# A transformer block on one core: the feed-forward input's scaling, rounding and clips at other slots of the turn

**Profiler page.** The page is one execution under the profiler, slowest core; times in us unless marked ns, Lnnn a source line. Parts: engine busy times, 40 slices in busy tenths (PEclk is TensorE's granted clock), DMA queues, the critical chain, the costliest instruction groups (busy, mean ns, idle before and its releaser), DMA issues.

```text
span 685.6 us, 13588 instructions
## 1 busy us (share of the span) xinstructions
PE 596.5 (87%) x4808; PEld 324.9 (47%) x4808; DVE 501.5 (73%) x1245; ACT 444.5 (65%) x894; POOL 467.3 (68%) x657
## 2 busy tenths in 40 slices
PE   1459999999999999898989999899989899998861
PEld 0224455555455555455555555455555555454330
DVE  3167767797888888787978888787878797877123
ACT  2203767776768686777767686767767686767741
POOL 7421766768687777767686877677676867757632
PEclk9995999999999999999999999999999999999985
DMA  6323040404122231404041221314041311200100
GB/s 155 90 68 102 9 123 3 130 18 111 37 74 69 48 87 31 119 18 130 18 113 35 75 68 44 93 25 123 20 119 29 92 40 46 78 12 18 33 16 15
DMA packets 83892, 43.48 MB, mean 63 GB/s; under 512 B 30672, under 2 KB 83728, under 8 KB 83728
## 3 DMA queue, kind: packets, MB, share of 16 engines
q1 hardware_dynamic: 82752, 42.34, 23.7%
q10 hardware_dynamic: 1072, 0.27, 0.2%
HBM read 8.66 MB, written 4.19 MB: 19 GB/s over the span
## 4 chain that ended last, share of the span: by engine, by line
PE 32%; POOL 25%; ACT 19%; issue 9%; SPq 9%; DMA 3%; DVE 2%; POOLq 0%; ACTq 0%; DVEq 0%
POOL probs L810 13%; ACT probs L533 12%; PE pv_ps L397 12%; PE max_ps L422 8%; PE score_ps L375 5%; SPq L285 4%; POOL ln L779 3%; ACT z L559 3%; DMA q_rows<-m_parts 3%; SPq L313 2%; POOL kf L844 2%; PE aux_ps L406 1%; PE score_ps L378 1%; POOL k L842 1%; ACT xn L567 1%
## 5 line engine op out<-in xcount | busy, mean ns | idle before, releaser
L620 DVE TENSOR_REDUCE neg_max<-max_ps 128x1 f32<-128x352 f32 (+15 forms) x768 | 374.6, 525 | 121.6 <-PE max_ps L422 119.2
L533 ACT ACTIVATE probs<-score_ps 128x512 f32<-128x512 f32 x640 | 344.3, 603 | 85.0 <-PE score_ps L375 65.4
L810 POOL TENSOR_SCALAR_AFFINE_SELECT probs<-probs 128x512 f32<-128x512 f32 x256 | 284.2, 1123 | 149.4 <-ACT probs L533 149.1
L422 PE MATMUL max_ps<-k_max,q_rows 104*128 104x32 bf16 (+15 forms) x1024 | 243.9, 304 | 17.9 <-DVE neg_max L620 10.7
L422 PEld LDWEIGHTS max_ps<-k_max,q_rows 104*128 104x128 bf16 x1024 | 122.5, 149 | 136.3 <-DVE neg_max L620 82.1
L397 PE MATMUL pv_ps<-probs,v_ones 128*32 128x512 f32 (+3 forms) x2048 | 180.4, 448 | 7.4 <-ACT y_raw L538 4.5
L375 PE MATMUL score_ps<-q_rows,k_rows 107*128 107x512 bf16 x256 | 89.6, 392 | 21.4 <-ACT probs L533 17.8
L397 PEld LDWEIGHTS pv_ps<-probs,v_ones 128*32 128x32 f32 x2048 | 47.9, 109 | 73.7 <-issue 59.2
L378 PE MATMUL score_ps<-q_rows,k_rows 107*128 107x384 bf16 x256 | 78.0, 332 | 0.3 <-ACT probs L533 0.3
L559 ACT ACTIVATE z<-x,ln 128x128 f32<-128x128 f32 x64 | 26.4, 482 | 59.9 <-POOL ln L818 59.9
L379 PE MATMUL score_ps<-q_rows,k_rows 107*128 107x128 bf16 x256 | 56.2, 220 | 0.0
(11 more groups left out here) (86 smaller groups left out, 553.2 us busy)
## 6 DMA issues: line engine op xcount, KB each, us to landing
q_rows<-q SPq DMA_DIRECT2D x144, 128.0 KB
xa<-in_L_attn_x_dram SPq DMA_DIRECT2D x16, 256.0 KB, 4.8
xr<-in_L_attn_x_dram SPq DMA_DIRECT2D x64, 64.0 KB, 2.6
out_dram<-o_sb SPq DMA_DIRECT2D x64, 64.0 KB, 2.1
k_max<-kf SPq DMA_DIRECT2D x16, 144.0 KB
k_max<-kf SPq DMA_DIRECT2D x16, 108.0 KB
q_rows<-one_hot SPq DMA_DIRECT2D x3, 512.0 KB, 6.7
q_rows<-m_parts SPq DMA_DIRECT2D x96, 8.0 KB, 2.6
```

Of the source, the lines that this page charges most:

```text
L422: s = pe.matmul(max_ps[:, k % 3, n * width:n * width + width], half[:, i:8 * T:NTILE], k_max[ring][0:K_MAX, n64, PAIR * second:PAIR * seco ...
L533: act.activation(probs[kind][:, 512 * n:512 * n + 512], score_ps[:, (ring + chunk) % 3], ACT.Exp, scale=SCALE).then_inc(exp_done, 1)
L620: dve.tensor_reduce(neg_max[:, p, tiles[0]:tiles[0] + n], src, AX_X, ALU.max, negate=True).then_inc(max_done, 1)
L810: pool.affine_select(out=v, in_=v, compare_op=ALU.is_ge, fill=0.0, base=0, pattern=[[0, 4], [1, TQ], [TQ, 8]], channel_multiplier=-1).then ...
```

**Timings so far.**

| | before |
|---|---|
| median of 3 runs | 688.29 us (686.21 to 690.42) |
| the profiled execution: time | 687.28 us |
| the profiled execution: span | 685.6 us |
| mean granted TensorE clock | 0.963 |
| busy share of the span: PE, PEld, DVE, ACT, POOL | 87%, 47%, 73%, 65%, 68% |
| chain that ended last, by engine | PE 32%, POOL 25%, ACT 19%, issue 9% |

**Reference program.**

```python
def _layernorm(x, eps=1e-05):
    return (x - mean(x)) / sqrt(var(x) + eps)

def attn(x, Wc_down, Wq_up, Wkv_up, Wc_proj):          # x: 16 x 512 x 128
    latent = x @ Wc_down
    q = (latent @ Wq_up).reshape(16, 512, 16, 8)
    kv = latent @ Wkv_up
    k, v = kv[..., :8], kv[..., 8:]
    att = einsum('bthd,bsd->bhts', q, k) / sqrt(8)
    att = softmax(where(causal, att, -inf))
    return einsum('bhts,bsd->bthd', att, v).reshape(16, 512, 128) @ Wc_proj

def ffn(x, ternary_weight, bias, act_scale):
    scale = maximum(act_scale, 1e-05)
    x_int = clip(round(x / scale), -127, 127)
    return einsum('bsi,oi->bso', x_int * scale, ternary_weight - 1) + bias

x = x + attn(_layernorm(x), ...)
x = x + ffn(_layernorm(x), ...)
```

**Change tried.** On ScalarE the four scalings z move from the end of slot 6 into slot 7: two after the slot's first two exponentials, two after the last two. The four scalings xn of the next sequence move from slots 7 and 8 (two after each) to the end of slot 8 and the start of slot 9. On VectorE the statistics of the second layernorm stand one at each place of slot 5 (before: two at each of the first two), the moments at (6, 0) instead of (5, 2), the clips at (8, 3) and (9, 1) instead of (8, 2) and (9, 0), xq at (9, 3) instead of (9, 2). Places (5, 1) and (9, 3) have no reduction of their own. On GpSimd `normalise2` stands at the head of slot 6 instead of the end of slot 5, `round_z` at the head of slot 8 instead of the end of slot 7, and the addition x1b in slot 9 instead of slot 8. No instruction is added or taken away.

```diff
 def exps(b, ring, unit):
...
                     ACT.Exp, scale=SCALE).then_inc(exp_done, 1)
+                    yield
+            def scale_input(it):
+                wait(act, z_rounded, it - 3)
+                wait(act, ln2_step, (it - 2) * 5)
+                for n in range(NT):
+                    act.activation(z[:, n, :], x1[:, n, :], ACT.Identity,
+                                   bias=ln2[:, 3, n:n + 1], scale=ln2[:, 4, n:n + 1]).then_inc(z_done, 1)
+                    yield
+            def scale_rows(it, ring, blocks):
+                if not isinstance(it, int) or it >= 0:
+                    wait(act, aux_filled, aux_use(it - 1, "Qtr") + 1)
+                wait(act, ln1_step, (it + 2) * 4)
+                for n in blocks:
+                    act.activation(xn[:, n, :], xa[:, (ring + 1) % RING, n, :], ACT.Identity,
+                                   bias=ln1[:, 3, n:n + 1], scale=ln1[:, 2, n:n + 1]).then_inc(xn_done, 1)
...
 # ScalarE, in turn()
+                    steps, extra = iter(()), iter(())
                     if slot < B_FROM and b:
-                        exps(it - 2, (ring - 2) % RING, UNITS - B_FROM + slot)
+                        steps = exps(it - 2, (ring - 2) % RING, UNITS - B_FROM + slot)
                     if slot >= B_FROM and m:
-                        exps(it - 1, (ring - 1) % RING, slot - B_FROM)
+                        steps = exps(it - 1, (ring - 1) % RING, slot - B_FROM)
+                    if slot == 7 and c:
+                        extra = scale_input(it)
+                    if slot == 9 and on(it, has_next):
+                        scale_rows(it, ring, (2, 3))
+                    for some in (steps, extra, steps, extra):
+                        next(some, None)
+                        next(some, None)
...
-                    if slot == 6 and c:
...
-                                           bias=ln2[:, 3, n:n + 1], scale=ln2[:, 4, n:n + 1]).then_inc(z_done, 1)
-                    if slot in (7, 8) and on(it, has_next):
...
-                        for n in ((0, 1), (2, 3))[slot - 7]:
...
+                    if slot == 8 and on(it, has_next):
+                        scale_rows(it, ring, (0, 1))
...
 # VectorE, in turn()
-                        stats(x1, st2, range(0, 2), ln2_stats)
-                    if at == (5, 1) and c:
-                        stats(x1, st2, range(2, NT), ln2_stats)
-                    if at == (5, 2) and c:
+                    if at[0] == 5 and c:
+                        stats(x1, st2, [at[1]], ln2_stats)
+                    if at == (6, 0) and c:
                         moments(st2, mv2, it - 3, ln2_stats, ln2_aggr)
...
-                    if at == (8, 2) and c:
+                    if at == (8, 3) and c:
                         wait(dve, z_rounded, it - 2)
...
-                    if at == (9, 0) and c:
+                    if at == (9, 1) and c:
...
-                    if at == (9, 2) and c:
+                    if at == (9, 3) and c:
                         wait(dve, clipped, (it - 2) * 2)
...
 # GpSimd, in turn()
+                    if slot == 6 and c:
+                        normalise2(it - 3)
                     if slot == 6 and m:
                         split_maxima(it, it - 1, 0)
+                    if slot == 8 and c:
...
+                        round_z(it - 3)
                     if slot < B_FROM and b:
                         select_causal(it - 2, UNITS - B_FROM + slot)
...
-                    if slot == 5 and c:
-                        normalise2(it - 3)
-                    if slot == 7 and c:
...
-                        round_z(it - 3)
-                    if slot == 8 and c:
+                    if slot == 9 and c:
                         pool.tensor_tensor(x1b[:, :, :], x1[:, :, :],
```

More of the change, by code:

```diff
@@ L553, in turn @@
                         act.copy(yT[:, :], aux_ps[:, :]).then_inc(aux_free, 1)
-                    if slot == 6 and c:
[L556 to L559, removed]
-                                           bias=ln2[:, 3, n:n + 1], scale=ln2[:, 4, n:n + 1]).then_inc(z_done, 1)
-                    if slot in (7, 8) and on(it, has_next):
-                        if not isinstance(it, int) or it >= 0:
-                            wait(act, aux_filled, aux_use(it - 1, "Qtr") + 1)
-                        wait(act, ln1_step, (it + 2) * 4)
-                        for n in ((0, 1), (2, 3))[slot - 7]:
-                            act.activation(xn[:, n, :], xa[:, (ring + 1) % RING, n, :], ACT.Identity,
-                                           bias=ln1[:, 3, n:n + 1], scale=ln1[:, 2, n:n + 1]).then_inc(xn_done, 1)
+                    if slot == 8 and on(it, has_next):
+                        scale_rows(it, ring, (0, 1))
                     if slot == 9 and on(it, has_next):
@@ L831, in turn @@
                         split_maxima(it, it - 2, 1)
+                    if slot == 6 and c:
+                        normalise2(it - 3)
                     if slot == 6 and m:
                         split_maxima(it, it - 1, 0)
+                    if slot == 8 and c:
+                        if not isinstance(it, int) or it > 3:
+                            wait(pool, aux_free, aux_use(it - 1, "Cffn") + 1)
+                        round_z(it - 3)
                     if slot < B_FROM and b:
@@ L859, in turn @@
                         pool.wait_ge(part_moved, 32)
-                    if slot == 5 and c:
-                        normalise2(it - 3)
-                    if slot == 7 and c:
-                        if not isinstance(it, int) or it > 3:
-                            wait(pool, aux_free, aux_use(it - 1, "Cffn") + 1)
-                        round_z(it - 3)
-                    if slot == 8 and c:
+                    if slot == 9 and c:
                         pool.tensor_tensor(x1b[:, :, :], x1[:, :, :],
```

**Predicted.** The prediction took TensorE to bound the turns, with its largest gap where ScalarE stands still. It counted 1.0 us in each of 13 full turns, 688.3 - 13 = 675 us, with a range of 667 to 686 us.

**Effect.** Change in run time: -2.9%.

The changed kernel took 668.8 us (median; 665.7 to 671.1) against 688.2 us, a ratio of 0.971 (95% interval 0.9683 to 0.9736): 19.4 us faster. Measured once more later it took 669.8 us against 687.9 us, 0.9757 (0.9722 to 0.9791). The forecast was 675 us with a range of 667 to 686 us.

A forecast was written before the change was run, and what follows sets the result against it.

The forecast's parts named there:

- The main cause: End of slot 6: ScalarE waits for GpSimd's ln before the scalings z, 59.9 us in 16 turns.
- The gap: Slot 7: the fourth score tile comes 1.36 us late in the turn shown; the change closes this TensorE gap.
- 1.0 us in each of 13 full turns: From 354 to 364 ScalarE limits (8.46 us of work) and starts about 1.0 us earlier, not 1.4: 13 us saved.
- A term that was put at nothing: New VectorE and GpSimd places: GpSimd's order up to ln stays, moments arrive in time, xq adds no wait; no gain counted.
- still be there in time: The second layernorm's moments on VectorE, some reductions later, should still arrive in time for GpSimd's ln.
- shouldn't wait longer: Slot 10: its transposes shouldn't wait longer, since xq keeps its order against the reductions at its new place.
- The way to the other side: Late moments make ln, rest of slot 7, xn and clips slip: 1 us more in 13 turns, about 701 us; slower 0.10.

**Why the prediction was right, and where its sum was off.**

The change took 19.4 us off a kernel of 688.2 us. **The main cause** was named: ScalarE stood still behind slot 6, waiting for GpSimd's ln, with the exponentials of slot 7 queued behind the scalings z. With that wait alone taken away (z scaled by constants, at its old place) the kernel took 670.1 us instead of 687.9 us, 17.8 us less (some 2.8 us of that at the kernel's two ends, which the change doesn't touch). With ScalarE's list alone changed it took 674.6 us, 13.3 us less, and once more 676.6 us, 11.2 us less; with VectorE's and GpSimd's lists alone it took 687.2 us, which is no change that the measurement can tell.

**The gap.** The forecast said that most of ScalarE's wait costs nothing and that TensorE pays only 1.36 us a turn, at the fourth score tile of slot 7. The trace agrees in part. The wait fell from 59.9 to 11.9 us over the kernel, the gap went to zero, and a quiet turn (measured from one yT copy on ScalarE to the next, with neither a late transfer nor a fall of the clock in it) went from 37.72 to 36.20 us, 1.52 us less. But the 17.8 us that TensorE waited for exponentials were not 1.36 us in each of 12 full turns: nine full turns had 1.36 us each, 12.2 us together, three had a stretch at the lower TensorE clock in the gap's place (a mean clock of 0.95 to 0.96 over the turn), and the other 5.6 us lay in the three turns behind them.

**The step that was mis-sized** is "1.0 us in each of 13 full turns". It held that ScalarE, which starts its stretch of slots 7 to 9 about 1.0 us earlier and has 8.5 us of work there, sets the pace. With only z moved into slot 7, that is about what came: 36.80 us a quiet turn, 0.92 us less than before. The forecast overlooked the other half of ScalarE's move: with the scalings xn moved out of slot 7 as well, the exponentials of slot 8 come sooner and the quiet turn is 36.16 us, a further 0.64 us, so a turn was worth 1.52 us and not 1.0. It also left out the end: there are 12 full turns, not 13, and the last turns with a feed-forward part, in which ScalarE waited 3.1 us each for ln too, brought 5.2 us more (from one yT copy to the next 35.24, 33.50 and 25.78 us before, 34.37, 31.90 and 23.05 us after; part of the last difference is the clock, which had a mean of 0.93 there before and 1.00 after).

**What was given back.** 12 quiet turns would save 18.2 us; the two profiles show 12.5 us over these turns (454.7 to 442.2 us). Of the changed kernel's turns some are longer than 36.20 us by 7.8 us in all, of the kernel before by 2.1 us. Two things make up most of that. The row maxima travel by three small transfers that land 2.1 to 6.1 us after issue, and the first scores of slot 10 wait for them: 5.1 us over the 12 turns, where it was 1.8 us before. TensorE now reaches slot 10 earlier, and the transfers are issued no sooner: in a turn of each profile the scores start 18.4 us behind the yT copy in place of 19.6 us, the transfers 12.9 us behind it in both. And a stretch of about 3.4 us at the lower TensorE clock (1.2 in place of 2.4 GHz) costs 1.5 us, where before it vanished in the gap.

**A term that was put at nothing is not nothing.** The forecast saw in the new places on VectorE and GpSimd only a risk (the moments would "still be there in time", xq "shouldn't wait longer"). Both held: the moments end 1.1 us before GpSimd starts on ln, and the transposes of xq don't wait in a full turn. But on top of ScalarE's list these places are worth 6.8 us (669.8 against 676.6 us, side by side), though either one alone adds nothing measurable to ScalarE's (674.7 us with VectorE's list, 673.6 us with GpSimd's) and no quiet turn gets shorter. The difference goes with the clock: in this pair the executions of the whole change had a mean of 0.970, those of ScalarE's list alone 0.957, and the profile of ScalarE's list alone has five full turns with a stretch at the lower clock, that of the whole change none. What in the two lists does that was not found, so the cause of these 6.8 us is not shown.

**The way to the other side**, moments that arrive late so that z slips behind slot 7, did not occur: z waits 0.28 us for ln in a full turn.

**What to carry to other kernels.**

Where an in-order engine waits for a small result, look at what stands in its queue behind the wait, and put ready work ahead of it; then price the gain at the next engine's gap, not at the wait's length, and look for what else stands in the newly full stretch (here xn, 0.64 us a turn). Slack hides disturbances: a kernel from which a regular gap has been taken feels late transfers and clock falls that cost nothing before, so compare quiet turns and disturbed turns separately. Parts that do nothing alone can matter together, so test them on top of the main one.

**What the runs showed of the hardware.**

**Falls of the clock behind a mostly busy TensorE.** In the changed kernel a wait of 2.99 us for the row maxima was followed by matmuls at about half speed (a pair of score tiles took 1.01 us in place of 0.59 us). But most falls come elsewhere: of 29 in the full turns of the ten profiles, four follow a wait of 1.9 to 3.0 us for the row maxima, and 25 begin 9.3 to 9.8 us behind the yT copy, in slot 6 or 7, behind a stretch in which TensorE was mostly busy. The first row is the stretch ahead of such a fall with ScalarE's list alone changed, the second the fall itself:

```profile
199.60:203.00 3.40, 2.86 (x27) 1.79 (x25) 2.93 (x12) 1.56 (x4) 3.14 (x6) 0.99 0.53 148
203.00:206.40 3.40, 3.40 (x24) 1.49 (x23) 1.38 (x4) 1.84 (x4) 2.81 (x8) 0.51 0.53 174
```

The Trainium skill, page "TensorE: Matmul & The Clock Gate", section "What's actually happening", says that the clock follows how busy the engine has recently been. The 2.99 us wait agrees with that; the fall behind 2.86 us of work in 3.40 us agrees with it less plainly. TensorE's work in that stretch was short maxima, products with v and 16-column multiplications, about 1 us of each. Turns with such a fall can follow one another: with ScalarE's and VectorE's lists changed, four in a row took 37.53 to 37.55 us each. The stretch ahead doesn't tell which turns have it: of its 3.40 us TensorE was busy for 2.85 to 2.88 us ahead of all 18 such falls with VectorE's old list and for 3.16 to 3.18 us ahead of the seven with its changed one, and the same stretch of a turn without a fall looks alike (2.86 us with the old list, 3.16 to 3.17 us with the changed one). What decides stays open.

**Two engines on one read path.** VectorE's xq starts just behind GpSimd's sum x1b in the kernel before and takes 1.73 us; where ScalarE's and GpSimd's lists are changed, it starts ahead of a mask and takes 0.68 us. GpSimd, then VectorE, in the kernel before:

```profile
363.81 1.27 POOL L868 TENSOR_TENSOR x1b<-x,bias_sb 128x512 f32<-128x512 f32 x1
...
363.91 1.73 DVE L701 SCALAR_TENSOR_TENSOR xq<-z_lo,z_hi 128x512 bf16<-128x512 f32 x1
```

With ScalarE's and GpSimd's lists changed:

```profile
247.10 0.68 DVE L717 SCALAR_TENSOR_TENSOR xq<-z_lo,z_hi 128x512 bf16<-128x512 f32 x1
...
247.21 1.51 POOL L826 TENSOR_SCALAR_AFFINE_SELECT probs<-probs 128x512 f32<-128x512 f32 x1 [0.18 <-ACT probs L533]
248.69 1.26 POOL L884 TENSOR_TENSOR x1b<-x,bias_sb 128x512 f32<-128x512 f32 x1
```

The Trainium skill, page "SBUF — State Buffer", section "Who interferes with whom", says that a VectorE instruction with two inputs in SBUF contends with a GpSimd instruction that reads SBUF, and that the later one waits. The trace agrees: xq is about 1.05 us longer when it starts 0.1 us behind x1b, and a mask that starts 0.1 us behind xq takes 1.51 us, where a lone one takes 1.09 us. It made no quiet turn longer: with ScalarE's list alone changed, where xq still takes 1.73 us, a quiet turn is 36.16 us, as it is with 0.68 us, since TensorE doesn't wait for xq.
